# Row maxima spread over six steps in two softmax attention stages, and a second bank for small products in a third without softmax

### Which function is being tuned?

```python
# layer 1 (inside its feed-forward block; names a1f_ in the profile): rotary positions, not causal
q, k = _apply_rope(q, sin, cos), _apply_rope(k, sin, cos)     # k and v come from a 64-wide latent
attn = jax.nn.softmax(jnp.einsum('bhqd,bhkd->bhqk', q, k) / np.sqrt(DH), axis=-1)
sa = jnp.einsum('bhqk,bhkd->bhqd', attn, v) @ Wo
# layer 2 (a2): causal
scores = (jnp.einsum('bshi,bthi->bsth', q, k) + mask) / math.sqrt(d)
wv = jnp.einsum('bsth,bthi->bshi', jax.nn.softmax(scores, axis=2), v) @ Wo
# layer 3 (a3): causal, no softmax
energy = (pressure - phase_threshold) / tau                    # pressure: scaled, masked scores
attn = 1.0 - jnp.tanh(energy) ** 2
attn = attn / (jnp.sum(attn, axis=-1, keepdims=True) + 1e-06)
out = jnp.einsum('bhij,bhjd->bhid', attn, v) @ Wo.T
```

### Which lines change?

In the two softmax stages, each half step now takes two tiles of maxima in every step of a quad. The tiles of quad g+1 are spread over the last two steps of quad g-1 and the first two of quad g; `rows` is made in the third step of quad g. `negmax` gets a second buffer, 8 more tiles and 4 more pick products move into the prologue, and the small units move to other steps. In a3 the small units alternate between two W banks (one V bank is given up for that), three of four squares are made on VectorE and one on ScalarE in place of two and two, and the small units move to other steps.

```diff
-    NV = 2
+    NV, NW = (1, 2) if squash else (2, 1)
...
-    next_tiles = [[], [], [], []] if squash else [tiles[0:6], tiles[6:12], tiles[12:16], []]
...
-        O, W = (st.enter_context(nc.psum_tensor(f"{name}_{n}", [P, T], F32)) for n in "OW")
+        O = st.enter_context(nc.psum_tensor(f"{name}_O", [P, T], F32))
+        WB = [st.enter_context(nc.psum_tensor(f"{name}_W{i}", [P, T], F32)) for i in range(NW)]
+        w_full, w_free = ([sem(f"{n}{i}") for i in range(NW)] for n in ("w_full", "w_free"))
...
-            negmax = sb("negmax", [P, NQ, 2, QUAD * QT])
+            negmax = sb("negmax", [P, 2, NQ, 2, QUAD * QT])
...
+        def maxima_at(b, s):
+            g, k = divmod(s, QT)
+            ahead = g + 1 + k // 2
+            if squash or (isinstance(b, int) and b == B - 1 and ahead >= NQ):
+                return 0, []
+            return ahead % NQ, tiles[4 * ((k + 2) % 4):4 * ((k + 2) % 4) + 4]
+
+        def rows_due(b, s):
+            g, k = divmod(s, QT)
+            if squash or k != 2 or (isinstance(b, int) and b == B - 1 and g + 1 >= NQ):
+                return None, 0
+            return (b, g + 1) if g + 1 < NQ else (b + 1, 0)
...
             def squash_weights(b, s):
...
-                for hh in range(2):
+                for hh in range(3):
+                    if hh == 2:
+                        dve.wait_ge(a_free, 2 * at + 4)
                     V.scalar_tensor_tensor(t(hh), t(hh), -1.0, t(hh), ALU.mult, ALU.mult).then_inc(squared, 1)
-                for hh in range(2):
-                    dve.wait_ge(squared, 2 * at + hh + 1)
+                for hh in range(3):
+                    dve.wait_ge(squared, 3 * at + hh + 1)
                     h = QUAD * g + hh
                     V.tensor_scalar(t(hh), t(hh), keep[:, h:h + 1], None, ALU.add).then_inc(minus_ready, 1)
-                for hh in range(2, 4):
-                    dve.wait_ge(act_squared, 2 * at + hh - 1)
+                for hh in range(3, 4):
+                    dve.wait_ge(act_squared, at + 1)
...
             def iteration(b):
...
                     maxima(gn, some[len(some) // 2:])
-                    if k == 2 and ahead:
+                    if k == 1 and some:
                         maxima_done(gn)
...
-                    if k == 3 and ahead:
-                        maxima_rows(bn, gn)
-                    if rope and s in (7, 8, 14, 15) and more:
-                        low_part("qkqk"[(7, 8, 14, 15).index(s)], s // 14, b + 1)
+                    if due is not None:
+                        maxima_rows(due, gd)
+                    if rope and s in (5, 6, 12, 13) and more:
+                        low_part("qkqk"[(5, 6, 12, 13).index(s)], s // 12, b + 1)
...
                 maxima_rows(0, 0)
+                maxima(1, tiles[0:8])
...
-                    for hh in (2, 3):
+                    for hh in range(3, 4):
                         t = weights[:, s % ring, hh, q0:T]
                         X(t, t, ACT.Square).then_inc(act_squared, 1)
...
-                pe.wait_ge(w_free, nW.value())
+                pe.wait_ge(w_free[nW.bank], nW.value())
+                W = WB[nW.bank]
+                if NW > 1 and kind in ("raw", "swap", "v", "out"):
+                    for bank, freed in copied["z" if kind == "out" else "x"]:
+                        pe.wait_ge(w_free[bank], freed)
...
+class Banks:
+    def __init__(self, n):
+        self.tallies, self.at, self.bank = [Tally() for _ in range(n)], 0, 0
+    def add(self):
+        self.bank = self.at % len(self.tallies)
+        self.at += 1
+        self.tallies[self.bank].add()
...
 def narrow_units(rope, squash):
...
     if squash:
-        table[2].append(("total", 2))
-        table += [[], [("z", 0), ("z", 1)], [("v", 0)] + pick(6) + [("total", 3)], [("v", 1)] + pick(7),
-                  raw("q", 1) + [("out", 0)], raw("k", 1) + [("out", 1)]]
+        table = [pick(4) + [("x", 0)], pick(5) + [("x", 1)], raw("q", 0) + [("total", 2)], raw("k", 0),
+                 [], [("z", 0), ("z", 1)], [("v", 0)] + pick(6) + [("total", 3)], [("v", 1)] + pick(7),
+                 raw("q", 1) + [("out", 0)], raw("k", 1) + [("out", 1)],
+                 pick(0) + [("total", 0)], pick(1), pick(2), pick(3), [("total", 1)], []]
     else:
-        table += [[("z", 0), ("z", 1)], [("out", 0), ("v", 0)], [("out", 1)] + pick(6), [("v", 1)] + pick(7),
-                  raw("q", 1), raw("k", 1)]
-    table += [pick(0), pick(1), pick(2), pick(3), [], []]
+        table = [pick(6) + [("x", 0)], pick(7) + [("x", 1)], late + raw("q", 0), raw("k", 0),
+                 [("z", 0), ("z", 1)], [("out", 0), ("v", 0)], [("out", 1), ("v", 1)], pick(0),
+                 pick(1), raw("q", 1), raw("k", 1), pick(2), pick(3), [], pick(4), pick(5)]
...
-    prologue += [("v", 0), ("v", 1)] + sum((pick(j) for j in range(4)), [])
+    prologue += [("v", 0), ("v", 1)] + sum((pick(j) for j in range(4 if squash else 6)), [])
```

More of the change, by code:

```diff
@@ L808, in attention_narrow @@
         VB = [st.enter_context(nc.psum_tensor(f"{name}_V{i}", [P, T], F32)) for i in range(NV)]
-        O, W = (st.enter_context(nc.psum_tensor(f"{name}_{n}", [P, T], F32)) for n in "OW")
-        (loaded, x_ready, a_full, a_free, v_full, v_free, w_full, w_free, o_full, o_free, used, setup, ready, hi_ready,
+        O = st.enter_context(nc.psum_tensor(f"{name}_O", [P, T], F32))
+        WB = [st.enter_context(nc.psum_tensor(f"{name}_W{i}", [P, T], F32)) for i in range(NW)]
+        w_full, w_free = ([sem(f"{n}{i}") for i in range(NW)] for n in ("w_full", "w_free"))
+        (loaded, x_ready, a_full, a_free, v_full, v_free, o_full, o_free, used, setup, ready, hi_ready,
          parts_ready, v_staged, v_copied, z_step, z_ready, resid) = (
-            sem(n) for n in ("loaded", "x_ready", "a_full", "a_free", "v_full", "v_free", "w_full", "w_free", "o_full",
+            sem(n) for n in ("loaded", "x_ready", "a_full", "a_free", "v_full", "v_free", "o_full",
                              "o_free", "used", "setup", "ready", "hi_ready", "parts_ready", "v_staged", "v_copied",
@@ L866, in present @@
                 return True
-            return 0 <= unit_batch(unit, b) < B
+            return 0 <= unit_batch(unit, b, squash) < B
         def part_index(n, t):
@@ L890, in _ @@
             G = nc.gpsimd
-            nW = Tally()
+            nW = Banks(NW)
             def rotate(n, t, bb):
                 i = 4 * bb + part_index(n, t)
-                pool.wait_ge(w_free, nW.value(2))
+                pool.wait_ge(w_free[0], nW.value(2))
                 G.tensor_tensor(raw[n][:, :], raw[n][:, :], cos[:, :], ALU.mult).then_inc(rope_step, 1)
@@ L911, in iteration @@
                         if unit is not None and present(unit, b):
-                            pass_unit(unit, unit_batch(unit, b))
+                            pass_unit(unit, unit_batch(unit, b, squash))
                     if squash:
@@ L934, in _ @@
             V = nc.vector
-            nW, nV = Tally(), Tally()
+            nW, nV = Banks(NW), Tally()
             dve.wait_ge(loaded, 16 * n_loads)
@@ L960, in _ @@
             else:
-                ch.link(V.memset(negmax[:, :, :, :], 0.0))
+                ch.link(V.memset(negmax[:, :, :, :, :], 0.0))
                 for i in range(2):
@@ L979, in maxima_done @@
                 dve.wait_ge(v_free, nV.value(NV))
-                V.tensor_copy(negmax[:, g, 1, :], negmax[:, g, 0, :]).then_inc(max_ready, 1)
+                V.tensor_copy(negmax[:, g % 2, g, 1, :], negmax[:, g % 2, g, 0, :]).then_inc(max_ready, 1)
             def maxima_rows(bb, g):
@@ L1004, in low_part @@
                 else:
-                    V.scalar_tensor_tensor(lo[n][:, t, :], W[:, :], scale if n == "q" else 1.0,
+                    V.scalar_tensor_tensor(lo[n][:, t, :], WB[nW.bank][:, :], scale if n == "q" else 1.0,
                                            hi[n][:, t, :].bitcast(F32), ALU.mult, ALU.subtract).then_inc(parts_ready, 1)
@@ L1020, in pass_unit @@
                 if kind == "out":
-                    dve.wait_ge(w_full, nW.value())
+                    dve.wait_ge(w_full[nW.bank], nW.value())
                     i = unit[1]
                     at = ds(bb * QT + 2 * i, 2)
-                    s = W[:, :].rearrange("p (q d) -> p q d", q=2)
+                    s = WB[nW.bank][:, :].rearrange("p (q d) -> p q d", q=2)
                     if rope:
@@ L1031, in pass_unit @@
                         dve.wait_ge(resid, bb * QT + 2 * i + 2)
-                    V.tensor_tensor(c.h[:, at, :], c.h[:, at, :], s, ALU.add).then_inc(w_free, 1)
+                    V.tensor_tensor(c.h[:, at, :], c.h[:, at, :], s, ALU.add).then_inc(w_free[nW.bank], 1)
                 elif kind == "raw" and not rope:
@@ L1035, in pass_unit @@
                     dve.wait_ge(parts_ready, 4 * bb + part_index(unit[1], unit[2]) + 1)
-                    dve.sem_inc(w_free, 1)
+                    dve.sem_inc(w_free[nW.bank], 1)
```

(68 more changed lines are left out.)

13 lines of the change are left out of this document (5 added, 8 removed).

### What does the profiler show before the change?

The page is one execution under the profiler, slowest core; times in us unless marked ns, Lnnn a source line. Parts: engine busy times, 40 slices in busy tenths (PEclk is TensorE's granted clock), DMA queues, the critical chain, the costliest instruction groups (busy, mean ns, idle before and its releaser), DMA issues. The chain is left out here.

```text
span 7676.8 us, 88139 instructions
## 1 busy us (share of the span) xinstructions
PE 6055.2 (79%) x28490; PEld 3657.5 (48%) x28490; DVE 3402.3 (44%) x7066; ACT 2814.3 (37%) x5690; POOL 555.2 (7%) x856
## 2 busy tenths in 40 slices
PE   5999998599599999778888599976888644477756
PEld 3555555356345555434444377754555422244433
DVE  3334434222235344445555322234444477555567
ACT  2444443122145445344554100003444311277750
POOL 1000000111200000011110000000000000033330
PEclk9999998799799999889999699988999855578875
DMA  1000000049500000000000100000000000000000
GB/s 36 0 0 0 0 0 0 22 166 314 184 1 0 0 0 0 31 0 0 0 0 0 37 0 0 0 23 6 0 0 0 11 0 0 6 1 0 0 2 22
DMA packets 91243, 165.62 MB, mean 22 GB/s; under 512 B 29891, under 2 KB 58500, under 8 KB 91012
## 3 DMA queue, kind: packets, MB, share of 16 engines
q1 hardware_dynamic: 83972, 147.53, 5.8%
q0 software_dynamic: 7168, 16.80, 0.8%
HBM read 143.29 MB, written 21.02 MB: 21 GB/s over the span
## 5 line engine op out<-in xcount | busy, mean ns | idle before, releaser
L2596 DVE TENSOR_REDUCE a_negmax<-a_S 128x2 f32<-128x1024 f32 (+3 forms) x512 | 420.8, 823 | 899.1 <-PE a_S L2524 899.1
L2522 PE MATMUL a_S<-a_kT,a_qT 72*128 72x512 f32 (+7 forms) x2048 | 571.8, 489 | 70.3 <-ACT a_prob L2579 41.5
L2579 ACT ACTIVATE a_prob<-a_S,a_negmax 128x512 f32<-128x512 f32 (+3 forms) x1024 | 529.4, 523 | 176.3 <-DVE a_negmax L2596 175.1
L1771 PE MATMUL f1s_D<-f1s_down,f1s_hT 128*128 128x256 f32 x2304 | 501.5, 380 | 15.0 <-DVE f1s_hT L1702 15.0
L1771 PEld LDWEIGHTS f1s_D<-f1s_down,f1s_hT 128*128 128x128 f32 x2304 | 436.9, 190 | 86.4 <-issue 28.1
L918 POOL TENSOR_TENSOR a_weights<-a_weights,triT 128x128 f32<-128x128 f32 x512 | 254.5, 522 | 2844.9 <-DVE a_weights L1081 2785.3
L1370 PE MATMUL a_A<-a_q_stacked,a_k_stacked 128*128 128x512 f32 (+3 forms) x1024 | 385.5, 423 | 59.0 <-DVE a_rows L992 48.9
L975 DVE TENSOR_REDUCE a1f_negmax<-a1f_V 128x1 f32<-128x512 f32 x512 | 334.8, 687 | 206.0 <-PE a1f_V L1347 205.0
L2555 PE MATMUL a_T<-ident,a_prob 128*128 128x128 f32 x2560 | 366.0, 285 | 29.4 <-DVE a_prob L2614 26.2
L2522 PEld LDWEIGHTS a_S<-a_kT,a_qT 72*128 72x128 f32 (+1 forms) x2048 | 251.8, 196 | 233.9 <-ACT a_prob L2579 118.2
L1224 ACT ACTIVATE a1f_weights<-a1f_A 128x1024 f32<-128x1024 f32 x256 | 260.7, 1024 | 249.8 <-PE a1f_A L1373 249.5
(11 more groups left out here) (473 smaller groups left out, 11156.6 us busy)
## 6 DMA issues: line engine op xcount, KB each, us to landing
moe_wg<-in_L_ffn_routed_gate_w SPq DMA_DIRECT2D x64, 512.0 KB, 5.7
moe_wu<-in_L_ffn_routed_up_w SPq DMA_DIRECT2D x64, 512.0 KB, 6.5
moe_wd<-in_L_ffn_routed_down_w SPq DMA_DIRECT2D x64, 512.0 KB, 5.7
moe_y_rows<-moe_y SPq DMA_DIRECT2D x64, 128.0 KB, 5.4
moe_x_rows<-f0s_xs SPq DMA_DIRECT2D x8, 512.0 KB, 2.9
f_saved<-h SPq DMA_DIRECT2D x1, 4096.0 KB, 13.5
f1s_down<-in_L_ffn_W_experts SPq DMA_DIRECT2D x8, 512.0 KB
r_old<-f_saved SPq DMA_DIRECT2D x8, 512.0 KB, 7.7
```

The lines of the kernel that those rows point to most:

```text
L1771: last = nc.tensor.matmul(Dn[n_dn % 2][:, r * D:(r + 1) * D], hT[:, j, (q + r) * P:(q + r + 1) * P], down[i][e][:, j, :], start=j == 0, st ...
L2522: nc.tensor.matmul(s[:, e, 0:n], lhs(e, q), rhs(e)[:, 0:n], start=True, stop=False)
L2579: last = nc.scalar.activation(self.prob[:, j % 2, e, self.at[q]:self.at[q] + n], self.bank(self.unit(j, q))[:, e, 0:n], ACT.Exp, bias=self ...
L2596: self.nc.vector.tensor_reduce(self.negmax[:, j % 2, q, :], self.bank(u)[:, :, 0:(q + 1) * P], AX, ALU.max, negate=True).then_inc(self.max ...
```

### How long did it take before?

| what | us |
|---|---|
| time before, median of 2 runs | 7672.16 (7669.43 to 7674.89) |
| the profiled execution: its time | 7678.5 |
| its span | 7676.8 |
| TensorE, busy in the span | 6055.2 (79%) |
| VectorE, busy in the span | 3402.3 (44%) |
| ScalarE, busy in the span | 2814.3 (37%) |
| granted TensorE clock, mean share of full speed | 0.879 |

### Did it help?

Faster: a run takes 5.4% less time than it did.

The kernel takes 7258.46 us (7255.16 to 7261.76, 2 runs) against 7672.16 us before: a ratio of 0.9461, 95% interval 0.942 to 0.9501. The profiled execution has a span of 7253.4 us at a mean granted clock of 0.886 of full speed.

A forecast was written before the change was run, and what follows sets the result against it. The prediction took TensorE to bound the two softmax stages and no engine to be full in a3. Its terms, 90 + 75 + 60 = 225 us, gave 7450 us, 2.9% less, range 7370 to 7565 us.

The forecast's parts named there:

- the first wait should vanish: Softmax stages: TensorE's wait for `rows` before each quad's first scores, 41.1 us in a1f and 48.9 in a2, vanishes: about 90 us.
- two thirds of a1f's 74 us: Softmax stages: two tiles per half step cut TensorE's waits for VectorE to empty a bank; with a2's 25 us, about 75 us.
- TensorE's own work stays as a floor: Softmax stages: no arithmetic is removed, so TensorE's busy time, 807 us in a1f and 732 in a2, stays as a floor.
- I expect 60 us from the stage: a3: the second W bank lets TensorE run one unit ahead and squares leave ScalarE, together 60 us.
- The moved squares: a3: 128 squares of about 0.4 us take about 50 us from ScalarE and give VectorE a similar load it can carry.
- The fear that waits would come back elsewhere: TensorE's waits may come back at W behind ScalarE's copies, and in a3 VectorE's longer queue may hold up W; no size.

### Why was the prediction wrong?

The prediction named the right causes and the right direction, and sized all three terms of its sum too small: 90 us for making `rows` (the maxima as the scores read them) a step earlier, 75 us for spreading the products for the maxima, 60 us for the third stage, a3, 225 us in all. The stages lost 292 us in the two with softmax, a1f and a2, and 136 us in a3.

**The main cause.** In the softmax stages TensorE is the limit, and it stopped at two places for VectorE: before the first scores of each quad, and before the third of three products that share two banks. Undoing either part brings its time back: with `rows` made a step later the two stages took 139 us longer, with the maxima in bunches of three 180 us longer. (That is 319 us together. With both undone at once 307 us came back, to 15 us above the kernel before.) In a3 the second bank for small products gave 121 of 136 us when it was the only change there.

**"With `rows` made one step earlier, the first wait should vanish: about 90 us."** It vanished, from 41.1 and 48.9 us to nothing, and the term was 139 us. The step that failed is taking the visible idle time as the whole price. When late `rows` were put back, 92 us returned as idle time and 47 us as longer busy time, with the clock at 0.97 and 0.95 where the changed kernel has 1.00. When TensorE repeated a product during the same wait, the clock stayed at 1.00 and 50 of the 139 us went away.

**"I count two thirds of a1f's 74 us and ... some 25 us" in a2, 75 us together.** The mechanism was right: with the bunches put back there were 127 waits in a1f for 128 half steps with three tiles. The term was 180 us (168 us with `rows` late as well). Two thirds was too careful, since a1f's wait fell from 74.0 to 6.5 us, and in a2 95 such waits of 38.0 us are gone; and here too 60 us of the 180 are busy time, a part of it slower restarts behind waits, at about 0.11 us each (an estimate).

**"No arithmetic is removed, so TensorE's own work stays as a floor."** The floor was read too high. TensorE was busy for 778 and 706 us before and for 729 and 651 us after, 104 us less, with the same products but for 16 in each stage that were moved ahead of it (some 7 us). Most of the rest goes with the clock and with restarts behind waits (estimates below), so a stage that is 86% busy could lose more than 14% of its time. The Trainium skill says, at the head of "Perfetto Trace Analysis", that matmul busy time is a bad measure of how near a kernel is to its limit, because matmuls are pipelined. This trace agrees that it is a bad measure, by those 104 us, though what made it mislead here was, as far as is known, the clock and the restarts.

**"I expect 60 us from the stage" without softmax.** It gave 136 us. I priced the bank by one pick product that waited 29.7 us, and counted a share for the squares. The step that failed is the price of the bank: all of TensorE's waits at it came to 166.5 us in the stage, and to 81.1 us with a second bank alone. These 85 us, less some 20 that came back as other waits, and a busy time of TensorE that was shorter by 55 us, at a clock that rose from 0.82 to 0.87, make the 121 us that the bank was worth. ScalarE, which needs the scores, waited 91.1 us for them before and 31.3 us with two banks. The moved squares, for which I had counted 50 us off ScalarE, did take about that off its busy time (531.7 to 479.7 us). The stage is 15 us shorter with them on top of the bank, in one trace of each; the ratio of the whole kernel can't tell that from nothing, and what they do without the bank isn't shown.

**The fear that waits would come back elsewhere** was not borne out in the softmax stages: idle time there is 16 and 21 us. In a3 it was in part: with three squares on VectorE, TensorE waits 18.7 us, ahead of small products, for inputs that VectorE makes, which it did not before. The new order of the small units, which could have helped or hurt, gave nothing: alone it left the two stages at 899 and 825 us, against 901 and 808 before.

What stays open: how the 104 us of busy time split. By the mean clocks some 40 us can be the clock's (2% of 900.6 and 3% of 808.2 us), some 30 us restarts (282 waits for `rows` and for an empty bank for maxima, at 0.11 us each) and 7 us the products moved ahead, all estimates, which leaves over 20 us. Open, too, is why a2 was some 17 us longer with the new order of units alone (its clock was 0.94 there, in one execution).

### What carries over to other kernels?

Where one engine sets the time and stops often and briefly for another, a stop can cost more than its idle time; in the two softmax stages here about 1.4 times as much (139 us for 100.6 us of visible waits, 1.6 us each). Match the size of a burst to the number of its banks: with two banks, two products in a row ran almost free here, and the third waited 127 times of 128. Where all small products go through one shared bank, price a second one by all waits at that bank (here 166.5 us, and 81.1 us with two), not by the wait of one product (29.7 us).

### What was not expected of the hardware?

TensorE's granted clock fell behind short waits: with `rows` made a step later, at 26 of TensorE's 62 waits for them. With TensorE busy for 0.07, 0.90, 0.00 and 0.31 us of four successive microseconds, among them one idle stretch of 1.73 us, the next ones ran at 0.86, 0.50, 0.50, 0.50 and 0.93, with TensorE fully busy; the product of 0.49 us took 0.78 us there. With the wait filled by repeated products the mean clock of both stages was 1.00 again, where it had been 0.97 and 0.95. The Trainium skill ("TensorE: Matmul & The Clock Gate", section "A second HAM failure mode: psum-queue depth-cycling") tells of a kernel whose short idle times between groups of matmuls make the clock swing between two levels. This case's trace shows such a swing, from 1.00 to 0.50 and back, at waits for another engine.
